# A decoder layer: eight deferred expert steps change their place, and a norm's transposes go in front of a product

**Trace summary.** One profiled execution on the slowest core, in us unless ns is written; L12 is line 12 of the kernel. 1 busy time (PEld: TensorE's weight loads), 2 busy tenths in 40 slices (PEclk: granted clock), 3 DMA queues, 4 the chain that ended last, 5 costly groups with the idle time before them and its releaser, 6 DMA issues.

```text
span 3171.0 us, 47901 instructions
## 1 busy us (share of the span) xinstructions
PE 2887.6 (91%) x16000; PEld 1603.7 (51%) x16000; DVE 2643.7 (83%) x7469; ACT 608.5 (19%) x969; POOL 1160.1 (37%) x1061
## 2 busy tenths in 40 slices
PE   7999989999899998899988999989989899899970
PEld 3664446644466444664456544564446644466430
DVE  5259888898878988799887989879897898878998
ACT  0331023210231113210132101321013210232000
POOL 1005623155322544126440273404633056231565
PEclk9999999999999999999999999999999999999995
DMA  4115844267433674237742475525844168442664
GB/s 153 41 54 191 265 140 128 80 205 246 139 119 113 202 243 126 91 126 230 238 136 69 144 257 187 151 62 175 273 160 140 60 204 277 139 134 86 203 179 123
DMA packets 214517, 498.56 MB, mean 157 GB/s; under 512 B 90000, under 2 KB 91408, under 8 KB 212208
## 3 DMA queue, kind: packets, MB, share of 16 engines
q0 software_dynamic: 150016, 281.21, 29.3%
q1 hardware_dynamic: 64240, 214.08, 19.8%
HBM read 734.14 MB, written 8.39 MB: 234 GB/s over the span
## 4 chain that ended last, share of the span: by engine, by line
PE 69%; DVE 18%; issue 6%; ACT 2%; DMA 2%; POOL 1%; DVEq 0%; SPq 0%; POOLq 0%; ACTq 0%
PE T L656 12%; PE OM L656 12%; PE S L667 12%; DVE nmax L922 4%; PE OM L597 4%; PE OM L625 4%; PE T L625 3%; PE T L597 3%; PE T L433 3%; PE OM L559 3%; DVE rowsG L1056 2%; PE OM L566 2%; DVE y3odd L1076 2%; PE S L533 2%; DVE nmax L917 2%
## 5 line engine op out<-in xcount | busy, mean ns | idle before, releaser
L1277 POOL DMA_INDIRECT rowsG<-table_dram,idx x1024 | 1127.2, 1101 | 1586.9 <-DVE y L1076 702.7
L1056 DVE CUSTOM_DVE_ANT_0 rowsG<-rowsG,x 128x512 f32<-128x512 f32 x1024 | 669.3, 689 | 112.4 <-DMA rowsG<-table_dram,idx 86.9
L667 PE MATMUL S<-ring,qT 128*128 128x512 f32 x1024 | 460.4, 592 | 0.4 <-DVE qT L1171 0.4
L656 PE MATMUL T<-actT,ring 128*128 128x512 f32 x1024 | 450.7, 593 | 0.0
L656 PE MATMUL OM<-actT,ring 128*128 128x512 f32 x1024 | 449.9, 592 | 0.0
L1076 DVE SCALAR_TENSOR_TENSOR y<-rowsG,gvalid,y 128x512 f32<-128x512 f32 x488 | 363.2, 744 | 5.7
L1076 DVE SCALAR_TENSOR_TENSOR y3odd<-rowsG,gvalid,y3odd 128x512 f32<-128x512 f32 x480 | 357.2, 744 | 0.0
L667 PEld LDWEIGHTS S<-ring,qT 128*128 128x128 f32 x1024 | 194.4, 190 | 245.9 <-issue 244.0
L656 PEld LDWEIGHTS OM<-actT,ring 128*128 128x128 f32 x1024 | 194.6, 190 | 244.9 <-issue 244.7
L656 PEld LDWEIGHTS T<-actT,ring 128*128 128x128 f32 x1024 | 193.9, 190 | 242.0 <-issue 241.1
L433 PE MATMUL T<-xT,ring 128*128 128x512 f32 x512 | 234.3, 606 | 15.2 <-DMA ring<-pieces_dram 15.2
(11 more groups left out here) (193 smaller groups left out, 3870.9 us busy)
## 6 DMA issues: line engine op xcount, KB each, us to landing
ring<-pieces_dram SPq DMA_DIRECT2D x336, 512.0 KB, 5.1
rot<-actT SPq DMA_DIRECT2D x128, 128.0 KB, 2.3
rowsG<-table_dram,idx POOLq DMA_INDIRECT x1024, 4.8
xT<-x_feat_dram SPq DMA_DIRECT2D x8, 1024.0 KB, 8.1
xres<-x_tok_dram SPq DMA_DIRECT2D x8, 1024.0 KB, 10.9
out_dram<-y POOLq DMA_DIRECT2D x32, 256.0 KB, 2.7
ctxT<-ctx_feat_dram SPq DMA_DIRECT2D x8, 240.0 KB, 11.7
bo_all<-rows_dram SPq DMA_DIRECT2D x2, 256.0 KB, 5.2
```

The source lines that it names most:

```text
L656: last = mm(gu_banks[k % 2][side], lhsT=w[:, c, (k % 2) * P:(k % 2 + 1) * P], rhs=actT[:, c, :], start=(c == 0), stop=(c == CC - 1))
L667: last = mm(accs[t], lhsT=hid[k % 2][:, t * P:(t + 1) * P], rhs=w, start=(k == 0), stop=(k == CHUNKS - 1))
L1056: return v.tensor_tensor_reduce(out=rowsG[:, g % SLOTS, 0:D], in0=rowsG[:, g % SLOTS, 0:D], in1=x2[:, t, :], scale=1.0, scalar=0.0, op0=AL ...
L1277: g.indirect_dma_start(out=rowsG[:, n % SLOTS, :], out_offset=None, in_=table, in_offset=bass.IndirectOffsetOnAxis(ap=idx[:, t, e:e + 1], ...
```

**Old kernel.**

| what | before |
| --- | --- |
| median of 3 runs | 3170.67 us (3169.25 to 3177.58) |
| the profiled execution's own time | 3172.77 us |
| its span in the profile | 3171.0 us |
| busy: TensorE, VectorE | 2887.6 us (91%), 2643.7 us (83%) |
| busy: ScalarE, GpSimd | 608.5 us (19%), 1160.1 us (37%) |
| mean granted TensorE clock | 0.977 |
| chain that ended last | TensorE 69%, VectorE 18%, issue 6%, ScalarE 2%, DMA 2%, GpSimd 1% |

**Task.**

```python
def reference(x, ctx, ...):
    x = layernorm(x + self_attn(x))          # 16 heads of 32, RoPE, causal
    x = layernorm(x + cross_attn(ctx, x))    # 16 heads of 32, 120 keys
    x = layernorm(x + ffn(x))
    return x

def ffn(x):
    q = x @ Wq.T                             # two halves, 4 heads
    sim = einsum(q, keys)                    # 128 keys for each half
    scores, indices = top 8 of the sums of both halves' top 8, for each head
    down, up = down_embed[indices], up_embed[indices]     # 8192 rows each
    w = silu(einsum('btd,bthkd->bthk', x, down)) * softmax(scores)
    experts = einsum('bthk,bthkd->btd', w, up)
    return silu(x @ Wg.T) * (x @ Wu.T) @ Wd.T + experts
```

**Change tried.**

`PLACES` has groups for the start, two rotations, twelve pieces of self maxima, twelve of self attention, the division, four norms, four cross maxima, four of cross attention, the division, and four norms. Four steps leave the first four pieces of the self maxima, and four leave cross attention (one from each piece); all eight are added behind the fourth norm of self attention, which then has 16 in place of 8. As the steps have a fixed order, all steps between these places sit four places earlier in the order. The second edit concerns both attentions: the transposes of the fourth norm stand in front of the last product of part 1 instead of behind it.

```diff
 PLACES = ([2]
           + [0, 2]
-          + [2, 2, 2, 2, 2, 2, 2, 2, 2, 2, 2, 0]
+          + [1, 1, 1, 1, 2, 2, 2, 2, 2, 2, 2, 0]
           + [4, 4, 4, 4, 4, 4, 4, 4, 4, 4, 4, 3]
           + [2]
-          + [0, 0, 0, 8]
+          + [0, 0, 0, 16]
           + [0, 0, 0, 0]
-          + [5, 5, 4, 3]
+          + [4, 4, 3, 2]
           + [2]
           + [2, 2, 1, 1])
@@
                 for j in range(CC):
                     project_part(b, first, piece, done, j, 1)
-                turn_norm(b, first + 3)
+                    if j == 2:
+                        turn_norm(b, first + 3)
                 for j in range(CC):
                     project_part(b, first, piece, done, j, 2)
```

**Effect.** The edit saved 1.1% of the run time.

The kernel after took 3135.12 us (median of 4 runs, 3130.79 to 3144.88) beside 3170.85 us for the kernel before (4 runs). The ratio is 0.9889, 95% interval 0.9868 to 0.9910: 35.7 us faster, where 45 had been forecast. The profiled execution took 3130.79 us, with a span of 3129.0 us and a mean granted clock of 0.982; it is the fastest of the four, so the traces show 42 us of gain rather than 36.

A forecast was written before the change was run, and what follows sets the result against it. TensorE was taken to bound the batch, with gains only where it waits for VectorE or ScalarE. The terms -15 - 9 - 10 - 11 = -45 us gave 3126 us, range 3108 to 3147; faster 0.92, same 0.05, slower 0.03.

The forecast's parts named there:

- The hole: VectorE's 8.50 us idle before the cross maxima: sixteen steps need about 11 of 13.7 us there and should cost nothing.
- The overrun that was feared: Before the cross maxima: row wait and sigmoid round trip overrun by 6 us in seven batches, 3181 us; slower 0.03.
- Cross attention: Transposes of the widened sums: three fewer expert steps free VectorE in time, 1.3 us x 7 = -9 us.
- The clock: Cross attention: a shorter gap may avoid the granted clock of 0.50 behind it; another 16 us, counted as 10.
- The self maxima: TensorE's waits for the maxima reductions: four steps out shrink long waits by 2.2 us in seven batches, -15 us.
- The transposes: TensorE's 32 waits of 0.7 us for the copies of norms: half vanish, 16 x 0.69 = -11 us.

**Why the prediction was right, and where it was too high.**

The main cause of the measured outcome is that eight expert steps left places where VectorE held TensorE up and went where VectorE had stood idle for 8.5 us. With the steps moved and the transposes left in place the kernel took 3143.88 us beside 3172.75; that is 28.9 us, where the whole change gave 35.7. Moving only the four steps of the self maxima gave 3159.06 us, only the four of cross attention 3161.65, both beside 3172.02: by the ratios 0.37% and 0.46%, which nearly add up to the 0.86% of both together.

- The hole, VectorE's idle time before the cross maxima, was said to take sixteen steps in about 11 us, at no cost. They took 11.2 us, no wait for rows or ScalarE arose in them, and the cross maxima took TensorE 11.2 us as before. Right. The overrun that was feared, from just these two waits, did not come. (Its price was set against a gain of 35 us instead of 45, without saying which 10 fall away.)
- Cross attention: 9 us were expected because VectorE would be free when the sums arrive. The gap fell from 2.43 to 1.11 us in all seven batches, 9.2 us. Right. (The prediction speaks of three fewer steps there; the change takes out four.)
- The clock: 10 of 16 us were counted, on the view that the long gap brings the clock down. The 16 were the fifth batch's loss times seven; over all batches that stage had lost 13.8 us (286.74 less 8 x 34.12, its length without the low clock). In the profiled run it won back 11.4 us (18.49 less the 8 x 0.89 that the transposes give), and of seven stretches at 0.50 there two were left. The size was right; the reason is only half shown. Over all eight traces, in batches with deferred steps, such a stretch came with a gap of 2.43 us in 33 of 35 and with one of 1.11 us in 9 of 21, then never longer than 3.4 us. So with the shorter gap it is rarer and shorter, but not gone. What else brings the clock down stays open.
- The self maxima: 2.2 us a batch were expected of four steps of 2.6 us, 15 us in all. The stage lost 12.3 us in the profiled run and 1.8 us a batch with these four steps moved alone: TensorE's longest wait there did not vanish but fell from 2.2 to 1.7 us. VectorE also waited more for rotated rows (13.6 us in 12 waits after, 10.4 in 5 before) and, counted from TensorE's entry into the stage, reached the addition behind the MLP later than before in four of seven batches, by up to 1.5 us. Mis-sized by 2 to 3 us.
- The transposes: "half of these vanish, 16 x 0.69 = -11 us". The waits did vanish, and each move shortened TensorE's stage by 0.89 us, 14 us in all. But the step that takes shorter TensorE stages for a shorter kernel failed for the half behind cross attention. The move alone was worth 4.8 us by the medians (3167.26 beside 3172.02). From the first addition to a cross residual to the first addition behind the MLP TensorE needs 203.44 us with the move (204.33 without). VectorE, which there works 183.3 us and mostly waits for gathered rows in the rest, took 203.9 to 206.8. With four VectorE instructions (3.2 us a batch) left out, the same move took the kernel from 3164.94 to 3148.54 us, 16.4 us, and the stretch took 203.44 us in four of six batches. So the loss was that of VectorE's chain, its work and its waits for rows together.

After the whole change the stretch took 204.2 to 207.2 us in six batches, on average 1.9 us over TensorE's 203.44; before, it was 0.7 us over 204.33. So some 7 us of what TensorE's stages won there did not become time. In the stages of TensorE this appears as 4.1 us more in the MLP and as part of the gain missing in the self maxima. The forecast began with "TensorE bounds the batch" and counted no term for VectorE there. TensorE is busy 91% of the span and waits only 0.4 us in the MLP before; yet VectorE's chain was as long to within a microsecond in five of six batches. The Trainium skill, Perfetto Trace Analysis, section Optimization Strategy, says that a kernel can have regimes between which the most-contended engine changes, and that gaps are then to be looked for within the regime, on the engine being optimized. This trace agrees, with the 204.33 us of TensorE beside VectorE's 204.3 to 207.3 before the change.

Why VectorE waits for rows now longer, now shorter is not explained: in that stretch it waited 13.9 to 17.5 us for them before and 14.6 to 17.4 after, from one batch to the next, while its work stayed at 183.0 to 183.7 us. That a lighter VectorE helped shows that its chain was the longer one, but not whether its work or these waits are to blame. The runs after the change spread over 14 us (3130.79 to 3144.88), which such variation may cause; that was only argued.

**What to carry to other kernels.**

Find, for every engine that works nearly without a gap, where its chain begins and ends, and compare lengths there; a wait taken from one engine is worth only what the other chain leaves. Waits for transfers belong to that length: here they were what varied. Work in an engine's fixed order gains most when moved from a place where that engine is late into one where it waits for the other. To learn whether a lost gain went to another engine, lighten that engine alone and repeat the change: here the same edit went from 4.8 to 16.4 us.

**What the runs showed of the hardware.**

In the stage of cross attention's widened sums the granted clock fell to 0.50 in all seven batches with deferred steps before, where TensorE waits 2.43 us in front of the transposes. With a wait of 1.11 us there it fell in four of seven (cross attention's steps moved alone), in three of seven (all eight steps moved) and in two of seven (the whole change), with the same matmuls. Behind self attention's sums, where the wait is 1.11 to 1.22 us, it fell in none of the eight traces. The sixteen transposes took 2.36 us at a granted clock of 1.00 and 3.80 at 0.50; where the low stretch covered only part of them, they took 2.8 to 3.8.

VectorE's waits for rows that GpSimd gathers came to 13 to 21 us a batch behind cross attention, for the same 80 dot products.
